# A loop of six times eight heads against all heads written out, in a two-layer graph attention kernel

**Profiler page.** One profiled execution on the slowest core, in us unless ns is written; L12 is line 12 of the kernel. 1 busy time (PEld: TensorE's weight loads), 2 busy tenths in 40 slices (PEclk: granted clock), 3 DMA queues, 4 the chain that ended last, 5 costly groups with the idle time before them and its releaser, 6 DMA issues.

```text
span 3737.8 us, 153662 instructions
## 1 busy us (share of the span) xinstructions
PE 3363.6 (90%) x65969; PEld 2514.4 (67%) x65969; DVE 3131.8 (84%) x3704; ACT 2810.1 (75%) x3757; POOL 1562.5 (42%) x1117
## 2 busy tenths in 40 slices
PE   4956676999899998999899988999999989999998
PEld 3445565777677766777667766776677766776665
DVE  4579996999899988899889988998889988886655
ACT  3456657888788887887878887887888887886655
POOL 3467773433543354334433353334533354223100
PEclk9978878999999999999999999999999999999999
DMA  5478783445454544445444544445544544323221
GB/s 184 142 229 223 223 252 119 150 144 189 152 165 138 171 156 163 139 142 181 151 146 145 180 155 149 155 138 174 166 153 137 186 161 134 110 85 100 76 67 47
DMA packets 314202, 567.61 MB, mean 152 GB/s; under 512 B 27656, under 2 KB 137736, under 8 KB 313480
## 3 DMA queue, kind: packets, MB, share of 16 engines
q1 hardware_dynamic: 313488, 557.41, 47.8%
HBM read 452.98 MB, written 104.33 MB: 149 GB/s over the span
## 4 chain that ended last, share of the span: by engine, by line
PE 64%; issue 10%; DVE 7%; ACT 6%; POOL 4%; DMA 1%; SPq 0%; ACTq 0%; DVEq 0%; POOLq 0%
PE ps_all L1031 19%; PE ps_all L1049 16%; PE ps_all L1014 11%; PE ps_all L1015 10%; PE ps_all L995 5%; DVE mpos L1210 3%; ACT steps L1098 3%; ACT E L1109 2%; PE ps_all L1013 2%; DVE mneg L1216 1%; PE ps_all L966 1%; DMA adjT_scratch<-strip 1%; POOL qq L882 1%; DVE stats L1249 1%; DVE strip_no L1238 1%
## 5 line engine op out<-in xcount | busy, mean ns | idle before, releaser
L1222 DVE TENSOR_TENSOR plo<-E 128x1024 f16<-128x1024 f32 x1024 | 1328.8, 1298 | 352.9 <-ACT E L1109 176.1
L1109 ACT ACTIVATE E<-ps_all,shift_h 128x1024 f32<-128x1024 f32 x1024 | 1139.0, 1112 | 533.2 <-PE ps_all L1015 490.9
L1098 ACT ACTIVATE steps<-src_bc,dst_up 128x512 bf16<-128x512 f32 x2048 | 1350.7, 712 | 47.3 <-DVE mpos L1210 21.5
L1049 PE MATMUL ps_all<-vs,E 128*128 128x65 f16 x16384 | 898.7, 195 | 5.2 <-DVE plo L1222 4.1
L1210 DVE TENSOR_TENSOR mpos<-steps,adjT 128x1024 bf16<-128x1024 bf16 x1024 | 807.9, 789 | 110.9 <-ACT steps L1098 88.9
L1031 PEld LDWEIGHTS ps_all<-uw,mpos 128*128 128x128 bf16 x16384 | 656.9, 100 | 349.9 <-issue 95.9
L1216 DVE TENSOR_TENSOR mneg<-adjT,mpos 128x1024 bf16<-128x1024 bf16 x1024 | 878.7, 858 | 5.5
L1049 PE MATMUL ps_all<-vs,plo 128*128 128x65 f16 x8192 | 865.2, 192 | 0.0
L1049 PEld LDWEIGHTS ps_all<-vs,E 128*128 128x128 bf16 x16384 | 813.3, 98 | 44.0 <-DVE plo L1222 5.2
L1031 PE MATMUL ps_all<-uw,mpos 128*128 128x65 f16 x16384 | 697.8, 197 | 127.4 <-DVE mpos L1210 126.7
L1014 PE MATMUL ps_all<-qT,kT 128*128 128x512 f16 x2048 | 791.3, 386 | 0.0
(11 more groups left out here) (113 smaller groups left out, 2344.1 us busy)
## 6 DMA issues: line engine op xcount, KB each, us to landing
uw<-uw_scratch SPq DMA_DIRECT2D x256, 520.0 KB, 3.8
vs<-v_scratch SPq DMA_DIRECT2D x256, 260.0 KB, 3.9
kT<-kT_scratch SPq DMA_DIRECT2D x256, 256.0 KB, 3.4
adj_s<-in_adj_dram SPq DMA_DIRECT2D x119, 512.0 KB, 5.5
adjT_scratch<-strip SPq DMA_DIRECT2D x118, 256.0 KB, 4.6
nmT_scratch<-strip_no SPq DMA_DIRECT2D x118, 256.0 KB, 4.7
adjT<-adjT_scratch SPq DMA_DIRECT2D x56, 512.0 KB, 4.8
nmT<-nmT_scratch SPq DMA_DIRECT2D x56, 512.0 KB, 5.6
```

The source lines that it names most:

```text
L1049: last = nc.tensor.matmul(psO[:, r, :], w, vs[:, jt, half * F1 : (half + 1) * F1], start=(jt == 0 and r == 0 and n == 0), stop=(jt == NT - ...
L1098: last = act.activation(steps[:, p % RING, t, :], src_bc[:, s.i, :], ACT.Relu, bias=dst_up[:, jt, s.gh : s.gh + 1], scale=STEP_UP)
L1109: act.activation(E[:, g % RING, :], psS[g % 2], ACT.Exp, bias=shift_h[:, s.i : s.i + 1], scale=SCALE).then_inc(e_ready, 1)
L1222: nc.vector.tensor_tensor(plo[:, g % 2, :], E[:, g % RING, :], Ehi[:, g % RING, :], ALU.subtract).then_inc(plo_done, 1)
```

**Timings so far.**

- time, median of 3 runs (lowest, highest): 3724.45 us (3716.97, 3734.61)
- the profiled execution: its time, its span: 3739.65 us, 3737.8 us
- TensorE matmul busy: 3363.6 us (90%)
- VectorE busy: 3131.8 us (84%)
- ScalarE busy: 2810.1 us (75%)
- GpSimd busy: 1562.5 us (42%)
- mean granted clock of TensorE: 0.955
- chain that ended last: TensorE, "issue", VectorE, ScalarE, GpSimd: 64%, 10%, 7%, 6%, 4%
- instruction fetches, two queues: 531 packets, 8.70 MB and 183 packets, 1.50 MB

**Task.**

```python
def _L0_gnn_ref(h, adj, W, a):
    hp = jnp.einsum('nd,hdf->hnf', h, W)
    a_src, a_dst = (a[:, :F], a[:, F:])
    f_src = jnp.einsum('hnf,hf->hn', hp, a_src)
    f_dst = jnp.einsum('hnf,hf->hn', hp, a_dst)
    e = jax.nn.leaky_relu(f_src[:, :, None] + f_dst[:, None, :], ALPHA)
    e = jnp.where(adj[None] > 0, e, NEG_FILL)
    att = jax.nn.softmax(e, axis=-1)
    out = jnp.einsum('hij,hjf->hif', att, hp)
    ...
    return jax.nn.elu(out)

def _L1_gnn_ref(x1, x2, v, adj):
    q = x1.reshape(n, HEAD_SIZE, -1).transpose(1, 0, 2) * SCALE
    ...
    scores = jnp.einsum('hnd,hmd->hnm', q, k)
    scores = jnp.where(adj > 0, scores, NEG_FILL)
    attn = jax.nn.softmax(scores, axis=-1)
    out = jnp.einsum('hnm,hmd->hnd', attn, vv)
    ...

x = _layernorm(x + _L0_gnn_ref(x, adj, L0_gnn_W, L0_gnn_a), axis=-1)
x = _layernorm(x + _L1_gnn_ref(x, L1_gnn_x2, L1_gnn_v, adj), axis=-1)
```

**Modification.** The loop goes on all four engines; slots 11 to 58 are written out like the others, and every slot's values are plain numbers. Strips are turned for slots 0 to 55 alone, so that 112 halves of strips are made where there were 118. The work of the slots is otherwise as it was.

```diff
--- before.py
+++ after.py
@@ -15,7 +15,6 @@
 I32 = mybir.dt.int32
 AX_X = mybir.AxisListType.X
 RMAX = bass.bass_isa.ReduceOp.max
-PE_ONLY = [mybir.EngineType.PE]
 
 SLOPE = 0.2
 EPS = 1e-5
@@ -89,7 +88,6 @@
     RING = 4
     GROUPS = NT // 2
     LAG = H + 2
-    LOOPS = NB - 2
     SLOTS = NB * H + LAG
     SCALE = float(F) ** -0.5
     assert D == H * F and F == 64 and N % IB == 0 and H % 2 == 0 and NT == 32
@@ -109,40 +107,34 @@
     out_b = out.rearrange("(b s p) d -> b p s d", s=SUB, p=P)
     adj_b = adj.rearrange("(b s p) j -> b p s j", s=SUB, p=P)
 
-    def slot(offset, b=None):
-
-
-
-
-        fixed = b is None
-        gb, gh = offset // H, offset % H
-        ab, ah = (offset - LAG) // H, (offset - LAG) % H
-
-        def by(n, per):
-            return n if fixed else b * per + n
+    def slot(T):
+
+        gb, gh = T // H, T % H
+        A = T - LAG
+        ab, ah = A // H, A % H
 
         return Slot(
-            T=by(offset, H), pair=by(offset // 2, H // 2), i=offset % 2, gb=by(gb, 1), gh=gh, A=by(offset - LAG, H), ab=by(ab, 1), ah=ah,
-            gat=not fixed or offset < NB * H,
-            gat_next=not fixed or offset + 1 < NB * H,
-            gat_before=not fixed or 0 < offset <= NB * H,
-            att=not fixed or 0 <= ab < NB,
-            att_next=not fixed or LAG <= offset + 1 < NB * H + LAG,
-            att_before=not fixed or offset > LAG,
+            T=T, pair=T // 2, i=T % 2, gb=gb, gh=gh, A=A, ab=ab, ah=ah,
+            gat=T < NB * H,
+            gat_next=T + 1 < NB * H,
+            gat_before=0 < T <= NB * H,
+            att=0 <= ab < NB,
+            att_next=LAG <= T + 1 < NB * H + LAG,
+            att_before=T > LAG,
             turned_anew=gb > 0,
             masked_anew=ab > 0 and ah == 0,
             next_masked_anew=ab >= 0 and ah == H - 1,
-            turns=not fixed or offset <= LAG,
-            turns_next=not fixed or offset <= LAG,
-            kv=fixed and offset < H,
-            kv_turn=fixed and offset <= H,
-            kv_end=fixed and offset == H,
+            turns=T < (NB - 1) * H,
+            turns_next=T + 1 < (NB - 1) * H,
+            kv=T < H,
+            kv_turn=T <= H,
+            kv_end=T == H,
             trans=gh == 0 and 0 < gb <= NB,
             trans_tail=gh == 1 and 0 < gb <= NB,
-            tb=by(gb - 1, 1),
+            tb=gb - 1,
             final=ah == 0 and ab >= 0,
-            has_y=not fixed or ab > 0,
-            fb=by(ab - 1, 1),
+            has_y=ab > 0,
+            fb=ab - 1,
         )
 
     with ExitStack() as whole:
@@ -643,7 +635,7 @@
             pool_held2 = sem(main, "pool_held2")
             dve_held = sem(main, "dve_held")
 
-            STRIPS = 2 * (LAG + 1 + H * LOOPS)
+            STRIPS = 2 * (NB - 1) * H
 
             def rows8(t, c):
                 return t[:, c * 8 : (c + 1) * 8]
@@ -670,7 +662,7 @@
 
                     def load_adj(n):
 
-                        b, h = min(n // 2 // H + 1, NB - 1), n // 2 % H
+                        b, h = n // 2 // H + 1, n // 2 % H
                         at = h * IB + n % 2 * HALF
                         sp.dma_start(adj_s[:], adj_b[b, :, :, at : at + HALF]).then_inc(adj_in, 16)
 
@@ -754,7 +746,7 @@
                                 load_adj(2 * T + 1)
                             if c == 1 and 2 * T < STRIPS:
                                 store_strip(2 * T)
-                            if c == 1 and 2 * T + 1 < STRIPS:
+                            if c == 1 and 2 * T + 2 < STRIPS:
                                 sp.wait_ge(adjn_ready, 2 * T + 2)
                                 load_adj(2 * T + 2)
                             if c == 1 and s.att and s.ah == 1 and s.ab < NB - 1:
@@ -945,12 +937,7 @@
                     hold(consts, 2)
                     hold(v_ones, 2)
                     mask_half(0, 0)
-                    for T in range(LAG + 1):
-                        head(slot(T))
-                    with pool.Fori(0, LOOPS) as b:
-                        for T in range(LAG + 1, LAG + 1 + H):
-                            head(slot(T, b))
-                    for T in range(LAG + 1 + H * LOOPS, SLOTS + 1):
+                    for T in range(SLOTS + 1):
                         head(slot(T))
 
                 @block.tensor
@@ -1078,12 +1065,7 @@
                             if k == 12 and s.turns:
                                 adj_half(s, 1)
 
-                    for T in range(LAG + 1):
-                        head(slot(T))
-                    with nc.Fori(0, LOOPS, engines=PE_ONLY, hint_back_edge=True) as b:
-                        for T in range(LAG + 1, LAG + 1 + H):
-                            head(slot(T, b))
-                    for T in range(LAG + 1 + H * LOOPS, SLOTS + 1):
+                    for T in range(SLOTS + 1):
                         head(slot(T))
 
                 @block.scalar
@@ -1188,12 +1170,7 @@
                                 for r in (2 * k - 24, 2 * k - 23):
                                     scaled(1, XA, r, y_ready)
 
-                    for T in range(LAG + 1):
-                        head(slot(T))
-                    with act.Fori(0, LOOPS) as b:
-                        for T in range(LAG + 1, LAG + 1 + H):
-                            head(slot(T, b))
-                    for T in range(LAG + 1 + H * LOOPS, SLOTS + 1):
+                    for T in range(SLOTS + 1):
                         head(slot(T))
 
                 @block.vector
@@ -1321,16 +1298,11 @@
                             if s.final and s.has_y:
                                 last_norm(s, k)
 
-                    for T in range(LAG + 1):
+                    for T in range(SLOTS + 1):
                         head(slot(T))
                         if T in (1, 2):
                             not_allowed(2 * T - 2)
                             not_allowed(2 * T - 1)
-                    with dve.Fori(0, LOOPS) as b:
-                        for T in range(LAG + 1, LAG + 1 + H):
-                            head(slot(T, b))
-                    for T in range(LAG + 1 + H * LOOPS, SLOTS + 1):
-                        head(slot(T))
 
 
 _INS = ["x", "adj", "L0_gnn_W", "L0_gnn_a", "L1_gnn_x2", "L1_gnn_v"]
```

**After the run.** Faster: a run takes 1.3% less time than it did.

The kernel took 3675.47 us (median of 4 runs, 3668.14 to 3686.84) against 3727.32 us before (4 runs, 3716.97 to 3734.61): the ratio is 0.9866, with a 95% interval of 0.983 to 0.9901, about 52 us less.

A forecast was written before the change was run, and what follows sets the result against it. TensorE, busy 90% of the span, was taken to bound the loop's slots. Back edges and exit (about 30 us), strips (2.7) and other engines' register work (about 5) summed to a 38 us gain: 3686 us, between 3655 and 3712.

The forecast's parts named there:

- Jumps back: At the loop's back edges: each costs 5.5 us more than the loop's end, five times, 27.5 us saved.
- The gaps of TensorE's waits: Six gaps before the same line, 27.6 us in all, read as five back edges and the exit, agreeing with 27.5.
- The loop's end: At the loop's exit, where no jump back is taken: its own gap, a step later, adds 2.2 us saved.
- The strips of the ninth block: Three slots without strips save six groups of eight transposes, 2.7 us on TensorE, and some ScalarE and VectorE work.
- The other engines' register work: In the stalls at a block's start, other engines no longer work out registers: about 5 us saved, estimated without a row.
- The other side: Rival: fetching straight code costs a 2.23 us gap in each of 48 slots, 107 us, about 3794 us; slower given 0.06.

**Why the prediction was right in its direction and its range, and too small in its main term.**

**The main cause.** Most of the 52 us, some 41, came from the five jumps back of the loop. In the kernel before, each engine stopped there at its own jump: TensorE 3.35 to 6.77 us in one branch, 24.8 in all, ScalarE 2.0 to 2.5 and VectorE 2.9 to 3.3 until their queues went on. TensorE's branch ended 2.4 to 2.8 us behind the start of a packet of its instructions, so it waited for code. TensorE, which runs without a pause between the stalls of a block's start, also came back at half speed: a granted clock of 0.53 for 5 us behind a branch of 6.21 us. With the heads written out on all engines and the unread strips left in, the kernel took 3684.88 us against 3728.53, 43.65 less, and the ten slots around the jumps (18, 19, 26, 27, 34, 35, 42, 43, 50 and 51) 41.0 us less than in the loop; the loop's end and the strips are the rest. The profiled run of the kernel before lies 12 us above the median of its runs, so sums of its slots are rather high.

**Jumps back, predicted 27.5 us, measured 41.0.** This is the term that was too small. The prediction took one jump, from slot 34 to 35, against the same place at the loop's end, where no jump is taken: 44.27 and 38.78 us up to the first gather of the next slot, 5.5 us apart, and that five times. The way was good and the reading was not: the gather that it took at the loop's end, at 3150.45 us, is the second of its slot. The first starts at 3147.87 us, from the transposes of the next queries 21.06 us as in written-out code (21.05), where it is 29.12 us over the jump. So this jump cost 8.1 us. Nor does it stand for all: measured alike the five cost 3.1, 6.4, 8.0, 8.6 and 4.6 us, 30.7 in all, so that five times 5.5 came near to that by luck, one gather read too late and one of the dearer jumps taken for all five. And the stretch ended too early: up to the second gather the five cost 35.0 us, over the ten slots 41.0; the low clock is behind the gap and not in it. The gaps of TensorE's waits (27.6 us, six times) were read rightly as five jumps and the loop's end, but with the end's 2.2 us in them their agreement with 27.5 was chance, and a gap is not the price.

**The loop's end, predicted 2.2 us.** Slots 58 and 59 took 102.43 us, and 96.46 with all written out and the strips kept: 6.0. The prediction counted the gap alone, 2.23 us.

**The strips of the ninth block, predicted 2.7 us.** Without them slots 56 to 59 take 7.6 us less, and the medians differ by 9.4. The prediction counted their time on TensorE. Slots 56 and 57, which begin a block and where TensorE waits for the other engines, have 6.3 of the 7.6; that the strips' work on these engines is what counts there was not shown.

**The other engines' register work, an estimate of 5 us.** No run shows it. The ten slots that begin a block and lie away from the jumps take 4.1 us less with all written out (572.7 us for 576.8), but 576.3 with the loop on TensorE alone, where the others have constants, and 569.9 with the loop begun two slots later, where all four engines work from the register; untouched code differs by as much between two traces (419.4 and 413.9 us for slots 1 to 10). The straight slots take 47.76 us with and without the loop, so the work is hidden there, as was said.

**The other side, a gap in every slot for straight code, 107 us.** It didn't come: slots 12 to 14 take 47.76 us in both, and TensorE's instructions came in 519 packets where there were 531. A loop this long is fetched anew in every pass in any case.

**What lies under the main cause.** TensorE's stop is not a price of the jump as such. With 128 harmless instructions ahead of the loop, the same five branches took 0.69 to 0.96 us; with the loop begun two slots later 0.36 to 0.41, and with 16 instructions ahead of that one 2.94 to 3.32. In the long branches of these kernels a packet of TensorE's instructions starts inside the branch, which ends 2.4 to 2.8 us later; in the short ones none does. The Trainium skill, page "Runtime: NRT & Kernel Launch", section "Instruction fetch mechanics", names the fetch of a branch's target block as a reason to write loops out. The traces of the long branches have that fetch. But a loop can also be kept at a smaller price: begun two slots later it took 3701.92 us, 26.6 less than the kernel before, where writing all out with the strips kept took off 43.65. Nor is TensorE's stop the whole: with the loop on TensorE alone the kernel took 3726.98 us, as before, and with the loop on ScalarE, VectorE and GpSimd alone 3712.03. The stops stand at the same boundary and overlap, so either alone keeps much of the loss. The jump of the kernel before also stood behind the head with the output's layer norm, in which TensorE waits for ScalarE and VectorE; two slots later a jump cost 1.3 us with a short branch and 3.1 with a long one, where it had cost 8.2. That the stops hide behind work in hand there is argued and not shown, for VectorE's were shorter too, 1.1 to 1.3 us for 2.9 to 3.3.

**Left open.** At which instruction the branch turns from short to long was not tried. Its length differs among the five jumps of one kernel since the packet starts 0.55 to 4.33 us into it; why it starts so late is not known. Whether the stops of ScalarE and VectorE go with the place of their code was not tried either. The part of the low clock in the loss was not measured by itself.

**What to carry to other kernels.**

Where engines loop together, look at the boundary of two passes in the chain of waits before the body: here five boundaries cost 41 us and the body nothing. Take a gap by the whole stretch up to the next undisturbed step, since the clock behind a gap and the stops of the other engines count too; count the steps from a fixed mark on both sides, so that like is set against like, and take all the boundaries and not one, which here cost from 3.1 to 8.6 us each up to the first gather. If a loop has to stay, try its jump where the bounding engine has work in hand, and move the loop by some instructions to see whether the branch gets short.

**What the runs showed of the hardware that was not expected.**

The length of a taken branch on TensorE hung on where the loop stood in its code: 3.35 to 6.77 us, with 128 instructions more 0.69 to 0.96, and in another loop 0.36 to 0.41 us and with 16 instructions more 2.94 to 3.32. The second loop began 4094 instructions behind the first by the trace's records, 2 short of 16 packets of 256, so that a few instructions may decide; that 16 can is shown. In the kernel before a packet of TensorE's instructions starts inside every taken branch, 2.4 to 2.8 us before its end; in the two kernels with short branches none does. Behind a branch of 6.21 us the granted clock was 0.53 for 5 us, behind one of 3.32 us it was 1.00, and behind one of 0.82 us, with a wait for VectorE after it, 0.66. TensorE's code comes in packets of 16384 bytes and that of other engines in packets of 8192: the second instruction queue moved 121 of these with all written out and with the loop on TensorE alone, and 184 with the loop on the three others.
